# Experts nearly back to back in a mixture of experts on one core, with feed-forward steps and the combine of kept rows behind them

### What does this kernel compute?

```python
# T = 1024, 8 experts, top 2, CAP = 320; xf: all 8192 tokens of 128, D_FF = 512
scores, experts = top_k(softmax(xf @ Wr), 2); scores = scores / scores.sum(-1)
y_fb = gelu(xf @ fw1 + fb1) @ fw2 + fb2          # for tokens that overflow an expert
for e in range(8):
    eligible = (experts == e).any(-1) & ~fb_mask
    keep = eligible & (rank < CAP);  overflow = eligible & ~keep
    fb_mask |= overflow
    y = where(overflow, y_fb, y)
    idx = nonzero(keep, size=CAP)
    y_e = gelu(xf[idx] @ W1[e] + b1[e]) @ W2[e] + b2[e]
    y = y.at[idx].add(y_e * w_e[idx])
out = layernorm(x + y)
```

### Which lines change?

Only the order of calls is changed on every engine. Within the drain of the attention pipeline the first two hidden layers begin earlier. The experts follow each other with few feed-forward pieces between them, and the hidden layer of expert e + 1 stands ahead of the output layer of expert e. The feed-forward outputs of steps 11 to 15 and the hidden layers of steps 13 to 15 come behind the last expert. The kept rows are read back once the expert outputs have landed, and combined between the residuals of steps 12 to 15. The ten indirect writes into the output stand together behind all plain stores. `expert_hidden` of an even expert now waits for its own copy of inputs only, not for that of its pair.

The parts left out of the diff move single hidden and gelu pieces of the first two steps within the drain of the pipeline in the same way, and drop `hidden(1, 2, 3)` behind it and `ff_residual(8)` ahead of `copy_inputs(0)`.

```diff
@@ -613,40 +613,45 @@
             for e in range(2):
                 load_w1(e)
                 load_w2(e)
-            for m in range(9):
+            for m in range(6):
                 load_x1(m + 2)
                 store_out(m)
+            load_x1(8)
+            load_x1(9)
+            store_out(6)
+            load_x1(10)
             load_w1(2)
+            load_w1(3)
+            load_w2(2)
+            store_out(7)
             load_x1(11)
-            load_w2(2)
+            store_out(8)
+            load_w1(4)
+            load_w2(3)
+            load_w1(5)
             store_out(9)
-            load_w1(3)
-            load_w2(3)
+            load_w2(4)
+            load_w1(6)
+            load_w2(5)
             load_x1(12)
-            load_w1(4)
-            load_w2(4)
+            load_w1(7)
             store_out(10)
-            load_w1(5)
-            load_w2(5)
+            load_w2(6)
+            load_w2(7)
             load_x1(13)
+
+            for i in range(2):
+                sp.wait_ge(ye_dma[i], 16 * PAIR_GROUPS * (PAIRS // 2))
+            for n, (first, end) in enumerate(COMBINED):
+                for k in range(TOP_K):
+                    sp.dma_start(y_kept[k][:, first:end, :], y_places[k][:, first:end, :]).then_inc(y_kept_dma[n], 16)
             store_out(11)
-            load_w1(6)
-            load_w2(6)
-            load_w1(7)
-            load_w2(7)
             load_x1(14)
             store_out(12)
             load_x1(15)
             store_out(13)
             store_out(14)
-            sp.wait_ge(out_sb, STEPS * 4)
             store_out(15)
-
-            for i in range(2):
-                sp.wait_ge(ye_dma[i], 16 * PAIR_GROUPS * (PAIRS // 2))
-            for n, (first, end) in enumerate(COMBINED):
-                for k in range(TOP_K):
-                    sp.dma_start(y_kept[k][:, first:end, :], y_places[k][:, first:end, :]).then_inc(y_kept_dma[n], 16)
 
             for i in range(2):
                 sp.wait_ge(out_dma[i], 16 * (STEPS // 2))
@@ -822,6 +827,8 @@
                 each(q, 4, values, 2)
                 each(q, 2, masks, 4, 5)
                 each(q, 4, scores, 11)
+                if q[3] is None and q[4] is not None:
+                    hidden(0, 0)
                 each(q, 0, project)
                 each(q, 3, scores, 0)
                 each(q, 3, scores, 1)
@@ -834,9 +841,11 @@
                 each(q, 2, maxima, 8, 9)
                 each(q, 3, scores, 4)
                 each(q, 2, masks, 8, 9)
+                if q[3] is None and q[4] is not None:
+                    hidden(0, 1)
                 each(q, 4, transpose_o)
                 if q[3] is None and q[4] is not None:
-                    hidden(0, 0)
+                    hidden(0, 2)
                 each(q, 3, scores, 5)
                 each(q, 3, values, 0)
                 each(q, 1, maxima, 0, 1)
...
@@ -854,11 +863,10 @@
                 each(q, 3, scores, 9)
                 each(q, 1, masks, 2, 3)
                 if q[4] is None and q[5] is not None:
-                    hidden(0, 2, 3)
-                    hidden(1, 0)
+                    hidden(1, 0, 1, 2)
                 each(q, 5, transpose_x1)
                 if q[4] is None and q[5] is not None:
-                    hidden(1, 1)
+                    hidden(1, 3)
                 each(q, 3, scores, 10)
 
             pipeline(pe, step)
@@ -920,7 +928,7 @@
 
             def expert_hidden(e):
 
-                pe.wait_ge(xgT_sb, e + 1 if e % 2 else e + 2)
+                pe.wait_ge(xgT_sb, e + 1)
                 pe.wait_ge(w1_dma[e % 2], e // 2 * 16 + 16)
                 for c in range(FC):
                     if e >= 1 or c >= 2:
...
@@ -997,50 +1004,44 @@
             ff_out(9, 0, 1)
             transpose_inputs(0)
             ff_out(9, 2, 3)
+
+            expert_hidden(0)
             transpose_inputs(1)
             hidden(11, 0, 1)
-
-            expert_hidden(0)
+            expert_hidden(1)
+            transpose_inputs(2)
+            expert_out(0)
+            transpose_inputs(3)
             hidden(11, 2, 3)
-            expert_out(0)
-            expert_hidden(1)
+            expert_hidden(2)
+            expert_out(1)
+            expert_hidden(3)
+            transpose_inputs(4)
             ff_out(10, 0, 1)
-            expert_out(1)
-            transpose_inputs(2)
+            expert_out(2)
+            transpose_inputs(5)
+            expert_hidden(4)
             ff_out(10, 2, 3)
-            transpose_inputs(3)
-            hidden(12, 0, 1, 2, 3)
-
-            expert_hidden(2)
-            ff_out(11, 0, 1)
-            expert_out(2)
-            expert_hidden(3)
-            ff_out(11, 2, 3)
             expert_out(3)
-            transpose_inputs(4)
-            hidden(13, 0, 1)
-            transpose_inputs(5)
-            hidden(13, 2, 3)
-
-            expert_hidden(4)
-            ff_out(12, 0, 1)
+            expert_hidden(5)
+            transpose_inputs(6)
             expert_out(4)
-            expert_hidden(5)
-            ff_out(12, 2, 3)
+            transpose_inputs(7)
+            hidden(12, 0, 1)
+            expert_hidden(6)
             expert_out(5)
-            transpose_inputs(6)
-            hidden(14, 0, 1)
-            transpose_inputs(7)
-            hidden(14, 2, 3)
-
-            expert_hidden(6)
-            ff_out(13, 0, 1)
+            expert_hidden(7)
             expert_out(6)
-            expert_hidden(7)
-            ff_out(13, 2, 3)
+            hidden(12, 2, 3)
             expert_out(7)
+
+            ff_out(11, 0, 1, 2, 3)
+            hidden(13, 0, 1, 2, 3)
+            ff_out(12, 0, 1, 2, 3)
+            hidden(14, 0, 1, 2, 3)
+            ff_out(13, 0, 1, 2, 3)
+            hidden(15, 0, 1, 2, 3)
             ff_out(14, 0, 1, 2, 3)
-            hidden(15, 0, 1, 2, 3)
             ff_out(15, 0, 1, 2, 3)
 
 
...
@@ -1152,13 +1159,13 @@
-            gelu(1, 0, 1, 2, 3)
+            gelu(1, 3)
-            gelu(3, 0)
+            gelu(3, 0, 1)
-            gelu(3, 1, 2, 3)
+            gelu(3, 2, 3)
@@ -1166,39 +1173,36 @@
             gelu(6, 0, 1)
             normalise(2)
             gelu(6, 2, 3)
-            gelu(7, 0, 1)
             normalise(3)
-            gelu(7, 2, 3)
-            gelu(8, 0, 1)
+            gelu(7, 0, 1, 2, 3)
             normalise(4)
-            gelu(8, 2, 3)
-            gelu(9, 0, 1)
+            gelu(8, 0, 1, 2, 3)
             normalise(5)
-            gelu(9, 2, 3)
+            gelu(9, 0, 1, 2, 3)
             gelu(10, 0, 1, 2, 3)
             normalise(6)
+            expert_gelu(0)
             gelu(11, 0, 1)
+            expert_gelu(1)
             normalise(7)
-            expert_gelu(0)
             gelu(11, 2, 3)
-            expert_gelu(1)
             normalise(8)
+            expert_gelu(2)
+            expert_gelu(3)
+            normalise(9)
+            expert_gelu(4)
+            expert_gelu(5)
+            normalise(10)
             gelu(12, 0, 1)
-            normalise(9)
+            expert_gelu(6)
+            expert_gelu(7)
             gelu(12, 2, 3)
-            expert_gelu(2)
-            normalise(10)
-            expert_gelu(3)
             gelu(13, 0, 1, 2, 3)
-            expert_gelu(4)
             normalise(11)
-            expert_gelu(5)
             gelu(14, 0, 1, 2, 3)
-            expert_gelu(6)
             normalise(12)
-            expert_gelu(7)
+            gelu(15, 0, 1, 2, 3)
             normalise(13)
-            gelu(15, 0, 1, 2, 3)
             normalise(14)
             normalise(15)
 
...
@@ -1733,34 +1736,26 @@
                                       ALU.add).then_inc(ye_sb, 1)
 
             copy_inputs(0)
+            ff_residual(8)
             copy_inputs(1)
+            copy_inputs(2)
+            expert_bias(0)
+            copy_inputs(3)
             ff_residual(9)
+            expert_bias(1)
+            copy_inputs(4)
+            expert_bias(2)
+            copy_inputs(5)
             add_fb2(10)
-            expert_bias(0)
+            ff_residual(10)
+            expert_bias(3)
+            copy_inputs(6)
+            expert_bias(4)
+            copy_inputs(7)
+            expert_bias(5)
             add_fb2(11)
-            expert_bias(1)
-            copy_inputs(2)
-            copy_inputs(3)
-            ff_residual(10)
-            add_fb2(12)
-            expert_bias(2)
-            expert_bias(3)
-            copy_inputs(4)
-            ff_residual(11)
-            copy_inputs(5)
-            add_fb2(13)
-            expert_bias(4)
-            expert_bias(5)
-            copy_inputs(6)
-            ff_residual(12)
-            copy_inputs(7)
-            add_fb2(14)
             expert_bias(6)
             expert_bias(7)
-            ff_residual(13)
-            add_fb2(15)
-            ff_residual(14)
-            ff_residual(15)
 
             def combine_rows(n):
                 first, end = COMBINED[n]
@@ -1791,14 +1786,23 @@
```

(80 more changed lines are left out.)

### What did one profiled run look like?

The page is one execution under the profiler, slowest core; times in us unless marked ns, Lnnn a source line. Parts: engine busy times, 40 slices in busy tenths (PEclk is TensorE's granted clock), DMA queues, the critical chain, the costliest instruction groups (busy, mean ns, idle before and its releaser), DMA issues.

```text
span 743.6 us, 20946 instructions
## 1 busy us (share of the span) xinstructions
PE 618.3 (83%) x6874; PEld 405.1 (54%) x6874; DVE 499.1 (67%) x1349; ACT 398.7 (54%) x837; POOL 386.6 (52%) x680
## 2 busy tenths in 40 slices
PE   1177999999999999999999999868987968999600
PEld 0034666666666666666666665535654745777400
DVE  7265787888888888888888886367897832122342
ACT  0104666767777677777777776735434342444300
POOL 7003455656566565665655656531245584663334
PEclk9988999999999999999999999979999999999955
DMA  2333343332423333233333331003112132541130
GB/s 62 81 108 96 104 125 82 86 87 76 100 73 85 84 77 95 71 82 87 76 90 77 86 80 30 17 9 107 46 40 57 47 89 79 153 118 61 53 94 25
DMA packets 95639, 57.53 MB, mean 77 GB/s; under 512 B 20438, under 2 KB 86311, under 8 KB 95568
## 3 DMA queue, kind: packets, MB, share of 16 engines
q1 hardware_dynamic: 93672, 53.14, 27.6%
q0 software_dynamic: 1920, 3.79, 1.7%
HBM read 32.04 MB, written 25.07 MB: 77 GB/s over the span
## 4 chain that ended last, share of the span: by engine, by line
PE 57%; DVE 13%; SPq 10%; issue 5%; DMA 5%; ACT 4%; POOL 4%; DVEq 0%; ACTq 0%; POOLq 0%
PE bank L741 11%; PE bank L705 8%; PE bank L756 8%; SPq L536 4%; PE bank L810 4%; PE bank L876 3%; PE bank L760 3%; PE bank L943 3%; SPq L521 3%; PE bank L786 2%; DMA stacked_parts<-parts 2%; PE bank L801 2%; PE bank L928 2%; PE bank L718 2%; PE bank L773 2%
## 5 line engine op out<-in xcount | busy, mean ns | idle before, releaser
L1837 POOL TENSOR_SCALAR_AFFINE_SELECT probs<-probs 128x256 f32<-128x256 f32 (+1 forms) x384 | 189.7, 499 | 179.9 <-ACT probs L1054 169.0
L1054 ACT ACTIVATE probs<-bank 128x512 f32<-128x512 f32 x384 | 215.4, 597 | 58.1 <-PE bank L741 57.9
L1311 DVE TENSOR_REDUCE row_max<-bank 128x2 f32<-128x512 f32 (+8 forms) x384 | 192.6, 550 | 40.1 <-PE bank L718 38.1
L741 PE MATMUL bank<-q_ring,KM 128*128 128x256 bf16 (+1 forms) x1024 | 143.7, 250 | 11.8 <-DMA q_ring<-shift_out 6.7
L741 PEld LDWEIGHTS bank<-q_ring,KM 128*128 128x128 bf16 x1024 | 70.1, 98 | 72.8 <-issue 33.4
L705 PE MATMUL bank<-KM,q_ring 128*32 128x512 bf16 (+6 forms) x1536 | 95.6, 336 | 12.3 <-DMA KM<-stacked_parts 7.1
L1067 ACT ACTIVATE KM<-bank,fb 128x512 f32<-128x512 f32 x64 | 42.9, 684 | 82.5 <-PE bank L810 81.5
L756 PE MATMUL bank<-probs,V 128*32 128x256 f32 x1024 | 81.7, 392 | 3.0 <-POOL probs L1837 3.0
L810 PE MATMUL bank<-x1T_all,fw 128*128 128x512 f32 x128 | 70.4, 677 | 8.3 <-ACT KM L1067 8.3
L876 PEld LDWEIGHTS bank<-fw,KM 128*128 128x128 f32 x512 | 61.7, 196 | 6.4 <-issue 5.1
L876 PE MATMUL bank<-fw,KM 128*128 128x128 f32 x512 | 63.3, 280 | 0.9 <-ACT KM L1067 0.9
(11 more groups left out here) (184 smaller groups left out, 1000.6 us busy)
## 6 DMA issues: line engine op xcount, KB each, us to landing
stacked_parts<-parts SPq DMA_DIRECT2D x128, 64.0 KB, 2.1
KM<-stacked_parts SPq DMA_DIRECT2D x128, 48.0 KB
q_ring<-stacked_parts SPq DMA_DIRECT2D x96, 48.0 KB
x_in<-in_L_attn_x SPq DMA_DIRECT2D x32, 128.0 KB, 2.2
stacked_parts<-parts SPq DMA_DIRECT2D x32, 128.0 KB, 2.0
x_rows<-x SPq DMA_DIRECT2D x32, 128.0 KB, 1.9
x_in<-x_rows SPq DMA_DIRECT2D x16, 256.0 KB, 3.0
w<-in_L_ffn_W SPq DMA_DIRECT2D x16, 256.0 KB, 4.0
```

The costliest lines, as they stand in the source:

```text
L741: mm = pe.matmul(score_ps[i % 2][:, h * width:(h + 1) * width], KM[b.mod][:, first + h, j, kb * P:(kb + 1) * P], QS[b.mod][:, j, kb * P:T] ...
L1054: act.activation(probs[:, i, :], score_ps[i % 2][:, :], ACT.Exp, scale=SCALE).then_inc(p_sb, 1)
L1311: reduced = dve.tensor_reduce(row_max[:, s, g0:g0 + count], max_ring[u % 2][:, at:at + count * keys].rearrange("p (g k) -> p g k", k=keys) ...
L1837: pool.affine_select(out=diag, in_=diag, pattern=[[0, heads], [1, P]], compare_op=ALU.is_ge, fill=0.0, base=0, channel_multiplier=-1).then ...
```

### How fast was the old version?

| | |
|---|---|
| median of 3 runs | 746.03 us (745.15 to 746.57) |
| profiled execution, its own time | 745.28 us |
| its span in the profile | 743.6 us |
| TensorE matmul busy | 618.3 us (83%) |
| VectorE busy | 499.1 us (67%) |
| ScalarE busy | 398.7 us (54%) |
| GpSimd busy | 386.6 us (52%) |
| mean granted TensorE clock | 0.95 of full speed |

### Faster or slower?

Run time went down by 3.8%.

The changed kernel takes 716.89 us (median of 4 runs, 715.26 to 719.49) against 745.65 us for the kernel before (median of its four runs): a ratio of 0.9616 (95% interval 0.9583 to 0.9650). The prediction was 730.5 us with a range of 725 to 738, so the direction was right and the gain almost twice what was forecast. The profiled execution took 719.49 us, with a span of 717.8 us. It is the longest of the four.

The account below looks back on a forecast made before the run. TensorE was taken to set the pace from 594 us to 704.6 us, followed by a 39 us serial tail. The sum was 746 - 8 (tail) - 8 (TensorE waits) = 730 us; predicted 730.5 us, range 725 to 738.

Parts of the forecast that it names:

- The waits of TensorE in the experts' stretch: TensorE behind the attention part: reordered input copies and step 15's hidden layer would remove waits; 8 us taken of 12.7.
- What slow matmuls cost: TensorE's last steps: 1.5 us of slower matmuls after the 4.03 + 0.87 us waits, 3.37 us against 1.88.
- The drain and the routing stretch: From the last attention value matmuls to the first expert transpose: the prediction had no term for a gain here.
- The wait of 3.30 us: On TensorE: part of it was put down to input copies standing behind the residual on VectorE.
- The tail: Serial work behind TensorE's end: moving the combine beneath the last feed-forward steps leaves 27 us, not 39; net gain 8.
- the 4 us for combines ahead of the last residual: VectorE: two combines, about 7 us together, ahead of the residuals of steps 14 and 15; 4 us given back.
- The rival: GpSimd falls behind on 35 indirect transfers; each expert waits 3 us, 8 x 3 us, giving 754 us; slower 0.02.
- 27 + 4: Tail: 27 us left for outputs, store's landing, ten writes and the end, plus 4 us given back for combines.

### Why was the prediction wrong in size?

The kernel went from 745.65 to 716.89 us. The main cause is that TensorE waits less behind the attention part, and runs fewer of its matmuls at the lower clock: of the 29 us gained there by the traces, 22.6 us lie ahead of TensorE's last matmul (4.6 in the drain of the attention pipeline, 3.0 in the routing, which runs from there to the first transpose of expert inputs, and 15.0 in the experts' stretch, from there to TensorE's end), and 6.5 us in the serial tail. Of the 22.6 us, 14.1 are idle time of TensorE and 8.5 are shorter matmul time (185.2 to 176.7 us). Packing the experts, the part of the change that one sees first, is not the main cause. With four small changes of order alone (the hidden pieces in the drain, four normalisations moved against the gelus, input copies ahead of other work on VectorE, the last hidden layer ahead of outputs) and the experts spread as before, the kernel took 725.24 us, a ratio of 0.9704 (0.9661 to 0.9746), and TensorE's stretch for the experts fell from 107.0 to 92.5 us, where the full change reached 92.0. The changed kernel with only its combine put back at the end took 722.40 us, so packing is worth 2.8 us beside those four by the medians, and by the traces 0.5 us of TensorE's stretch.

Point by point:

- **The waits of TensorE in the experts' stretch** (3.03, 3.30, 4.03 and 0.87 us, with 1.5 us of slower matmuls behind the third) were summed to 12.7 us, of which the prediction took 8, "as new short waits will appear". This is the first step that failed. The stretch gained 15.0 us: 11.0 us of idle time and 3.9 us of matmul time. Little came back: 0.6 us more waiting for gelus (2.99 against 2.44), and some 1.6 us of slower matmuls behind the first wait for gathered rows, which stands just ahead of the stretch and grew from 1.75 to 2.55 us. With the order of the last steps changed alone, the waits of 4.03 and 0.87 us and the 1.5 us of slow matmuls gave 6.45 us. The discount of over a third was not read from any row.
- **What slow matmuls cost** was counted for one wait only, and the rows held more of it: behind the wait of 3.03 us four hidden matmuls took 3.05 us against 1.88, behind that of 3.30 us eight hidden matmuls took 5.23 against 3.85. The mean granted clock of the stretch rose from 0.95 to 0.98 of full speed with the same 524 matmuls. The Trainium skill, "TensorE: Matmul & The Clock Gate", section "What's actually happening", says that the throttled clock is the default and activity releases it, the two levels being 1.2 and 2.4 GHz. The trace agrees in kind: each of the three long waits in the stretch is followed by matmuls that take longer than the same ones elsewhere.
- **The drain and the routing stretch** were left at zero, though the diff touches both. This is the second step that failed, worth 7.6 us, almost as much as the whole gain ascribed to TensorE. The pieces in the drain alone gave 4.2 us there and 1.6 back, when TensorE came early to the first matmuls that count the tokens of each expert and waited 2.94 us (1.33 before) for VectorE. Much of the drain's gain is the clock: it was granted at 0.62 of full speed there before and at 0.87 in the changed kernel, and 2.9 of the 4.6 us are matmul time. Moving four normalisations against the gelus, alone, cut the routing stretch by 4.4 us (92.0 to 87.6) and the kernel to a ratio of 0.9936 (0.9911 to 0.9961). That of step 0, put one gelu later, gave 1.9 of them: TensorE no longer waited 1.66 us for a gelu behind it. The other three, put ahead of the gelus, gave 2.5 and shortened a ring in which the normalisation waited for a gelu, VectorE 3.40 us for the normalisation, TensorE 3.55 us for VectorE, and the next gelu for TensorE.
- **The wait of 3.30 us** was put down in part to the order of the input copies and the residual, yet it stands in the sum of 12.7 us in full. What held VectorE was a bias addition for a later step, waiting 10 us for its load; the copy stood behind it, and the load itself was issued late, behind a store that waited for a normalisation. The profile names the last releaser, the copy, and only VectorE's own idle time names the load.
- **The tail** was forecast to gain 8 us and gained 6.5 (39.0 to 32.5). The mechanism held: the load of kept rows and the combines left the tail, and the writes ran 1.28 us apart. With the combine put back at the end, TensorE's stretch stayed at 92.0 us and the tail was 38.7. Of its terms, the last outputs came 10.2 us behind TensorE (9.6 forecast, with the 4 us for combines ahead of the last residual), the first write started 3.2 us behind them (2.5 forecast for the store's landing, which took 2.3), the writes 12.5 and the end 6.6, as forecast. The terms sum to 32.5; the forecast's own terms sum to 27 + 4 = 31.
- **The rival**, that GpSimd falls behind on its indirect transfers and each expert waits 3 us, did not come: GpSimd was busy for 57.4 of the 92.0 us, and the only wait for gathered rows is that of the first expert, 2.55 us against 1.75.

What the large part of the change buys is room for the early combine, 6.2 us by the tails. Even that can be had otherwise: with the four small edits, the kept rows loaded behind the store of step 13, and combines behind the last residual, the tail was 30.0 us and the kernel took 714.59 us, a ratio of 0.9579 (0.9542 to 0.9616) with the experts spread. Against the changed kernel's 0.9616 (0.9583 to 0.9650) that is not shown to be faster, as the intervals overlap, but the early combine does not need packed experts. How the 8.0 us of the two VectorE edits divide between them stays open; neither ran alone. Open too is where the rest of the 2.8 us lies that packing gives by the medians. The routing stretches of the kernels with both the drain's pieces and the moved normalisations (89.5 and 89.0 us) fit the sum of the two effects: 4.4 us gained, 1.6 given back at that count.

### What carries over to other kernels?

When one engine paces a stretch and others are half idle, read each of its waits back to the engine that really held it (the idle time of the releaser, then its releaser), and turn the one order that causes it; in the experts' stretch those waits were repaid here with little coming back, though slow matmuls can move to behind another wait. Cost every hunk of a diff in its own stretch, the small ones too: four normalisations moved against the gelus gave 4.4 us where the packed experts gave TensorE's stretch 0.5. For a serial tail, put only what does not depend on the last result ahead of it, and nothing in front of the instruction that the last result needs: combines ahead of the last residual delayed it by 3.6 us, where combines behind it delayed the writes by 1.8 us.

### What did the runs show of the hardware?

The indirect writes start 1.28 us apart where their rows are ready, each busy for 0.97 us on GpSimd with 0.30 us between, and land 2.3 us after issue; where they wait for VectorE the distance is longer (3.1 us once in the kernel with small edits and an early combine, experts spread). The span ends 6.6 us after the end of the last write's issue, in the kernel before as in the changed one; the landing explains at most 2.3 us of it.

A wait of TensorE costs more than its length when the matmuls behind it run slower. In these traces that came to 1.4 us behind the wait of 3.55 us (16 matmuls in 3.42 us instead of 2.00), 1.2 us behind that of 3.03, 1.4 us behind that of 3.30, 1.2 us behind one of 2.94 (four matmuls in 3.16 us instead of 1.96), 1.5 us behind that of 4.03, and 1.6 us behind one of 2.02 (four in 3.49 us instead of 1.93). Behind the waits of 1.75 us in the kernel before and 1.82 us in the one with four small edits the same 16 matmuls took 1.95 us, so nothing was lost there.
